# Three convolution steps on two images at a time: new orders for four engines, and GpSimd takes more of the inner columns

### What does this kernel compute?

```python
x = _L0_conv_ref(x, ...)          # attention block
for _ in range(3):
    t = relu(conv3x3(x, w1) + b1)
    x = x + (1 / 3) * (conv3x3(t, w2) + b2)
x = relu(x)
```

### Which lines change?

New orders within one iteration on all four engines, another assignment of PSUM pairs, and no skew: every call of an iteration belongs to g, but for one edge call that closes the one before. GpSimd now makes the inner pieces of x for both images and still those of h for image 1; VectorE keeps the inner pieces of h for image 0. Ahead of the first iteration VectorE makes the inner pieces of x for image 0 as before, now in another order. The new orders are given whole, the old ones stand in the listing above.

```diff
@@ -952,9 +952,9 @@
         NW, NC = 2, 4
         COUNT = B // 2 * STEPS
         PSUM_PAIR = {
-            (0, 0, 0): 3, (0, 0, 1): 0, (0, 0, 2): 2, (0, 0, 3): 1, (0, 1, 0): 0, (0, 1, 1): 3, (0, 1, 2): 1,
-            (0, 1, 3): 2, (1, 0, 0): 3, (1, 0, 1): 0, (1, 0, 2): 1, (1, 0, 3): 2, (1, 1, 0): 0, (1, 1, 1): 3,
-            (1, 1, 2): 1, (1, 1, 3): 2
+            (0, 0, 0): 2, (0, 0, 1): 3, (0, 0, 2): 0, (0, 0, 3): 1, (0, 1, 0): 2, (0, 1, 1): 3, (0, 1, 2): 0,
+            (0, 1, 3): 1, (1, 0, 0): 3, (1, 0, 1): 2, (1, 0, 2): 1, (1, 0, 3): 0, (1, 1, 0): 2, (1, 1, 1): 3,
+            (1, 1, 2): 0, (1, 1, 3): 1
         }
 
         xs, cols = top["xs"], top["cols"]
@@ -1072,18 +1072,16 @@
             eng.tensor_tensor(r[:, :, 2, :], even_odd[:, 0], even_odd[:, 1], ALU.add)
             eng.tensor_tensor(r[:, :, 3, :], even_odd[:, 1], even_odd[:, 0], ALU.subtract).then_inc(inner_done[i][c], 1)
 
-        def mix_h(eng, g, i, c, parts):
+        def mix_h(eng, g, i, c, part):
             eng.wait_ge(h_done[i][c], g + 1)
-            for part in parts:
-                part(eng, 1, i, c, h[i][:, CHUNK * c:CHUNK * (c + 1), :])
-
-        def mix_x(eng, g, i, c, parts):
+            part(eng, 1, i, c, h[i][:, CHUNK * c:CHUNK * (c + 1), :])
+
+        def mix_x(eng, g, i, c, part):
 
             if g + 1 == COUNT:
                 return
             wait(eng, x_added[i][c // 2], g + 1)
-            for part in parts:
-                part(eng, 0, i, c, image(g + 1, i)[:, CHUNK * c:CHUNK * (c + 1), :])
+            part(eng, 0, i, c, image(g + 1, i)[:, CHUNK * c:CHUNK * (c + 1), :])
 
...
@@ def pe_iteration (the old order is in the listing above) @@
             if steps[1]:
                 pe_edges(pe, g - 1, 1, 1, 1)
+            if steps[0]:
                 wait(pe, m1_out[0][1], turn(g - 1, 1))
                 wait(pe, m1_out[1][1], turn(g - 1, 1))
+                pe_products(pe, g, 0, 0, 2)
                 wait(pe, sums_done[0][1], turn(g - 1, 1))
                 wait(pe, sums_done[1][1], turn(g - 1, 1))
+                pe_products(pe, g, 0, 0, 3)
+                wait(pe, y_done[0][1][0], turn(g - 1, 1))
+                wait(pe, y_done[1][1][0], turn(g - 1, 1))
+                pe_products(pe, g, 0, 0, 0)
                 wait(pe, y_done[0][1][1], turn(g - 1, 1))
                 wait(pe, y_done[1][1][1], turn(g - 1, 1))
+                pe_products(pe, g, 0, 0, 1)
+                pe_edges(pe, g, 0, 0, 2)
+                pe_edges(pe, g, 0, 0, 3)
+                pe_edges(pe, g, 0, 0, 1)
+                pe_edges(pe, g, 0, 0, 0)
+                wait(pe, m1_out[0][0], turn(g, 0))
+                wait(pe, m1_out[1][0], turn(g, 0))
+                pe_products(pe, g, 0, 1, 2)
+                wait(pe, sums_done[0][0], turn(g, 0))
+                wait(pe, sums_done[1][0], turn(g, 0))
+                pe_products(pe, g, 0, 1, 3)
+                pe_edges(pe, g, 0, 1, 2)
+                pe_edges(pe, g, 0, 1, 3)
+                wait(pe, y_done[0][0][0], turn(g, 0))
+                wait(pe, y_done[1][0][0], turn(g, 0))
+                pe_products(pe, g, 0, 1, 0)
+                wait(pe, y_done[0][0][1], turn(g, 0))
+                wait(pe, y_done[1][0][1], turn(g, 0))
+                pe_products(pe, g, 0, 1, 1)
+                pe_edges(pe, g, 0, 1, 0)
+                pe_edges(pe, g, 0, 1, 1)
+                wait(pe, m1_out[0][1], turn(g, 0))
+                wait(pe, m1_out[1][1], turn(g, 0))
+                pe_products(pe, g, 1, 0, 3)
+                wait(pe, sums_done[0][1], turn(g, 0))
+                wait(pe, sums_done[1][1], turn(g, 0))
+                pe_products(pe, g, 1, 0, 2)
+                wait(pe, y_done[0][1][0], turn(g, 0))
+                wait(pe, y_done[1][1][0], turn(g, 0))
+                pe_products(pe, g, 1, 0, 1)
+                pe_edges(pe, g, 1, 0, 2)
+                pe_edges(pe, g, 1, 0, 3)
+                wait(pe, y_done[0][1][1], turn(g, 0))
+                wait(pe, y_done[1][1][1], turn(g, 0))
+                pe_products(pe, g, 1, 0, 0)
+                pe_edges(pe, g, 1, 0, 1)
+                pe_edges(pe, g, 1, 0, 0)
+                wait(pe, sums_done[0][0], turn(g, 1))
+                wait(pe, sums_done[1][0], turn(g, 1))
+                pe_products(pe, g, 1, 1, 2)
+                wait(pe, m1_out[0][0], turn(g, 1))
+                wait(pe, m1_out[1][0], turn(g, 1))
+                pe_products(pe, g, 1, 1, 3)
+                pe_edges(pe, g, 1, 1, 2)
+                pe_edges(pe, g, 1, 1, 3)
+                wait(pe, y_done[0][0][1], turn(g, 1))
+                wait(pe, y_done[1][0][1], turn(g, 1))
+                pe_products(pe, g, 1, 1, 0)
+                wait(pe, y_done[0][0][0], turn(g, 1))
+                wait(pe, y_done[1][0][0], turn(g, 1))
+                pe_products(pe, g, 1, 1, 1)
+                pe_edges(pe, g, 1, 1, 0)
+
@@ def act_iteration, new order @@
+        def act_iteration(act, g, steps):
             if steps[0]:
                 act_m1(act, g, 0, 0, 0)
                 act_m1(act, g, 0, 1, 0)
+                act_hidden(act, g, 0, 0)
+                act_hidden(act, g, 1, 0)
+                act_hidden(act, g, 0, 1)
+                act_m1(act, g, 0, 0, 1)
+                act_hidden(act, g, 1, 1)
+                act_m1(act, g, 0, 1, 1)
+                act_hidden(act, g, 1, 2)
+                act_hidden(act, g, 0, 3)
+                act_hidden(act, g, 0, 2)
+                act_hidden(act, g, 1, 3)
+                act_m1(act, g, 1, 0, 0)
+                act_m1(act, g, 1, 1, 0)
+                act_m1(act, g, 1, 0, 1)
+                act_m1(act, g, 1, 1, 1)
+            if steps[0]:
+                act_result(act, g, 0, 0)
+                act_result(act, g, 1, 0)
+                act_result(act, g, 0, 1)
+                act_result(act, g, 1, 1)
 
@@ def dve_iteration, new order @@
         def dve_iteration(dve, g, steps):
             if steps[0]:
+                dve_sums(dve, g, 0, 0, 0)
+                dve_sums(dve, g, 0, 1, 0)
+                dve_y(dve, g, 0, 0, 0, 1)
+                dve_y(dve, g, 0, 0, 0, 0)
+                dve_y(dve, g, 0, 1, 0, 1)
+                dve_y(dve, g, 0, 1, 0, 0)
+                mix_h(dve, g, 0, 0, inner)
+                mix_h(dve, g, 1, 0, outer)
+                mix_h(dve, g, 0, 1, inner)
+                mix_h(dve, g, 0, 1, outer)
                 dve_sums(dve, g, 0, 0, 1)
+                mix_h(dve, g, 1, 1, outer)
                 dve_sums(dve, g, 0, 1, 1)
                 dve_y(dve, g, 0, 0, 1, 0)
                 dve_y(dve, g, 0, 1, 1, 1)
                 dve_y(dve, g, 0, 1, 1, 0)
+                dve_y(dve, g, 0, 0, 1, 1)
+                mix_h(dve, g, 0, 0, outer)
+                mix_h(dve, g, 1, 2, outer)
+                mix_h(dve, g, 0, 2, inner)
+                mix_h(dve, g, 0, 2, outer)
+                mix_h(dve, g, 1, 3, outer)
+                mix_h(dve, g, 0, 3, inner)
+                mix_h(dve, g, 0, 3, outer)
+                dve_sums(dve, g, 1, 0, 0)
+                dve_sums(dve, g, 1, 1, 0)
+                dve_y(dve, g, 1, 0, 0, 1)
+                dve_y(dve, g, 1, 1, 0, 0)
+                dve_y(dve, g, 1, 0, 0, 0)
+                dve_x(dve, g, 0, 0)
+                dve_y(dve, g, 1, 1, 0, 1)
+                dve_x(dve, g, 1, 0)
+                mix_x(dve, g, 1, 1, outer)
+                mix_x(dve, g, 0, 1, outer)
+                dve_sums(dve, g, 1, 0, 1)
+                mix_x(dve, g, 1, 0, outer)
+                mix_x(dve, g, 0, 0, outer)
+                dve_sums(dve, g, 1, 1, 1)
+                dve_y(dve, g, 1, 0, 1, 0)
+                dve_y(dve, g, 1, 1, 1, 0)
+                dve_y(dve, g, 1, 1, 1, 1)
+                dve_x(dve, g, 1, 1)
+                dve_y(dve, g, 1, 0, 1, 1)
+                dve_x(dve, g, 0, 1)
+                mix_x(dve, g, 1, 2, outer)
+                mix_x(dve, g, 0, 2, outer)
+                mix_x(dve, g, 0, 3, outer)
+                mix_x(dve, g, 1, 3, outer)
 
         def pool_iteration(pool, g, steps):
-            if steps[1]:
-                mix_x(pool, g - 1, 1, 2, (inner,))
-                mix_x(pool, g - 1, 1, 3, (inner,))
-                mix_x(pool, g - 1, 1, 1, (inner,))
-                mix_x(pool, g - 1, 1, 0, (inner,))
             if steps[0]:
-                mix_h(pool, g, 1, 3, (inner,))
-                mix_h(pool, g, 1, 2, (inner,))
-                mix_h(pool, g, 1, 1, (inner,))
-                mix_h(pool, g, 1, 0, (inner,))
+                mix_h(pool, g, 1, 0, inner)
+                mix_h(pool, g, 1, 1, inner)
+                mix_h(pool, g, 1, 2, inner)
+                mix_h(pool, g, 1, 3, inner)
+                mix_x(pool, g, 0, 1, inner)
+                mix_x(pool, g, 0, 0, inner)
+                mix_x(pool, g, 1, 1, inner)
+                mix_x(pool, g, 1, 0, inner)
+                mix_x(pool, g, 1, 2, inner)
+                mix_x(pool, g, 0, 2, inner)
```

(39 more changed lines are left out.)

### What does the profiler show before the change?

The page is one execution under the profiler, slowest core; times in us unless marked ns, Lnnn a source line. Parts: engine busy times, 40 slices in busy tenths (PEclk is TensorE's granted clock), DMA queues, the critical chain, the costliest instruction groups (busy, mean ns, idle before and its releaser), DMA issues. The chain is left out here.

```text
span 1263.3 us, 20220 instructions
## 1 busy us (share of the span) xinstructions
PE 1163.3 (92%) x6594; PEld 618.0 (49%) x6594; DVE 1113.2 (88%) x1609; ACT 647.6 (51%) x1518; POOL 353.6 (28%) x296
## 2 busy tenths in 40 slices
PE   3169999999999999999995999999999999999994
PEld 2156776776677677667752333333333333333331
DVE  4648999999999999999995699999999999999994
ACT  1356777778777777877751223323322522342331
POOL 3112322322232232123223223332333233332330
PEclk9989999999999999999997899999999999999997
DMA  7000111111110111111000000003000300020003
GB/s 295 25 26 24 29 27 34 27 27 32 27 31 25 33 25 27 31 28 32 9 18 9 1 1 1 1 1 67 1 1 1 68 1 1 1 51 17 1 1 67
DMA packets 87508, 35.34 MB, mean 28 GB/s; under 512 B 70209, under 2 KB 86850, under 8 KB 86930
## 3 DMA queue, kind: packets, MB, share of 16 engines
q1 hardware_dynamic: 85634, 33.81, 10.0%
q0 software_dynamic: 768, 0.33, 0.1%
q10 hardware_dynamic: 1040, 0.35, 0.1%
HBM read 26.09 MB, written 8.39 MB: 27 GB/s over the span
## 5 line engine op out<-in xcount | busy, mean ns | idle before, releaser
L1012 PE MATMUL acc<-mixed,cwp 128*128 128x512 f32 x768 | 365.2, 613 | 11.4 <-DVE mixed L1073 10.8
L1030 ACT ACTIVATE y<-acc,cols 128x1024 f32<-128x1024 f32 x96 | 109.9, 1200 | 295.6 <-PE acc L1022 294.6
L1012 PEld LDWEIGHTS acc<-mixed,cwp 128*128 128x128 f32 x768 | 136.0, 191 | 238.7 <-issue 233.0
L1022 PE MATMUL acc<-mixed,cwp 64*64 64x512 f32 x1536 | 195.0, 606 | 4.6 <-DVE mixed L1066 4.6
L769 POOL TENSOR_TENSOR rstd<-var,half 128x8 f32<-128x8 f32 x32 | 80.2, 2506 | 382.0 <-DVE var L733 382.0
L485 DVE TENSOR_TENSOR prod<-qkv 128x1024 f32<-128x1024 f32 x128 | 155.6, 1218 | 3.9 <-DVE qkv L675 1.5
L495 DVE TENSOR_TENSOR prod<-attn,qkv 128x1024 f32<-128x1024 f32 x128 | 153.1, 1215 | 0.0
L521 PE MATMUL b<-consts,prod 128*128 128x128 f32 x1024 | 139.2, 281 | 1.2 <-DVE prod L485 1.0
L1046 DVE TENSOR_TENSOR y<-y,acc 128x512 f32<-128x512 f32 x192 | 120.7, 677 | 21.2 <-PE acc L1022 20.3
L1038 DVE TENSOR_TENSOR y<-y,acc 128x512 f32<-128x512 f32 x192 | 118.5, 675 | 13.1 <-ACT y L1030 11.2
L540 PE MATMUL b<-consts,prod 128*128 128x128 f32 x1024 | 128.8, 273 | 0.8 <-DVE var L733 0.3
(11 more groups left out here) (165 smaller groups left out, 1634.4 us busy)
## 6 DMA issues: line engine op xcount, KB each, us to landing
xs<-in_x SPq DMA_DIRECT2D x4, 2048.0 KB, 16.4
xa<-in_x SPq DMA_DIRECT2D x32, 256.0 KB, 2.7
xr<-in_x SPq DMA_DIRECT2D x64, 128.0 KB, 2.7
out_y<-xs SPq DMA_DIRECT2D x32, 256.0 KB, 4.6
cw<-in_L_conv_w POOLq DMA_DIRECT2D x2, 144.0 KB, 4.1
consts<-in_consts ACTq DMA_DIRECT2D x1, 192.0 KB
group<-in_consts SPq DMA_DIRECT2D x1, 64.0 KB
w1n<-in_L_conv_w ACTq DMA_DIRECT2D x1, 64.0 KB
```

The source lines that it names most:

```text
L1012: pe.matmul(psum[PSUM_PAIR[v, q, j]][i][:, :, :], weights(v, i, j).rearrange("p n o -> p (n o)"), mixed[v][i][:, s0:s0 + WIDE, j, :], star ...
L1022: m = pe.matmul(psum[PSUM_PAIR[v, q, j]][i][out, :, :], edge_weights(v, i, j)[rows, :], mixed[v][i][rows, s0 + near:s0 + near + WIDE, j, : ...
L1030: act.activation(pairs(y[i][q][:, :, :]), m1, ACT.Identity, bias=cols[:, (6, 8)[v]:(7, 9)[v]]).then_inc(m1_out[i][q], 1)
```

### How fast was the old version?

| | before |
|---|---|
| time, median of 3 runs | 1265.24 us (1265.09 to 1265.44) |
| profiled execution: its time / its span | 1265.25 / 1263.3 us |
| first matmul of the convolutions | 695.98 us |
| one iteration, from one run of 24 edge matmuls (starts 862.88) to the next (908.31) | 45.43 us |
| 1000 to 1080 us: TensorE, VectorE, GpSimd busy | 79.16, 77.98, 23.61 of 80 us |
| granted TensorE clock, 760 to 1160 us | 1.00 |

### Faster or slower?

Change in run time: -1.6%.

| | before | after |
|---|---|---|
| time, median | 1265.34 us (1265.09 to 1266.8, 4 runs) | 1244.65 us (1243.6 to 1245.66, 4 runs) |
| ratio, 95% interval | | 0.9836 (0.9824 to 0.9848) |
| span of the profiled execution | 1263.3 us | 1242.5 us |
| TensorE / VectorE / GpSimd busy | 1163.3 / 1113.2 / 353.6 us | 1147.9 / 1104.6 / 417.1 us |
| first matmul of the convolutions | 695.98 us | 687.58 us |

The change made the kernel 1.6% faster. The two traces divide the 20.8 us of the span at two marks that both kernels have: the first run of 32 edge matmuls, behind the same 16 product matmuls, and the end of the last matmul. Up to the first mark 6.8 us are gone, between the marks (538.9 and 529.7 us) 9.2 us, and behind the second (18.6 and 13.8 us) 4.8 us. The granted TensorE clock is no part of the 9.2 us: from 710 to 1220 us it was 1.00 in both.

A forecast was written before the change was run, and what follows sets the result against it. The prediction took TensorE to bound the convolutions, with VectorE close behind. From 1265.2 us it took 13 for fewer turns and 3 for the start, and added 1 for stalls: 1250 us, range 1240 to 1261.

The forecast's parts named there:

- Turns of TensorE between the 128x128 and the 64x64 shape: TensorE's steady iterations: ten pairs of runs become seven, each costing 0.37 us beyond its work, saving 13 us in twelve iterations.
- The start: Pipeline start: the first matmul waits for only the first four inner chunks, not nearly all of x, saving some 3 us.
- The wait for GpSimd: After the update of x, GpSimd's eight half pieces stall TensorE 0.1 us each, 1 us in all.
- the prediction's strongest contrary case: GpSimd and VectorE delay each other; TensorE waits 2 us more per iteration, 24 us, giving 1273 us; slower overall had 0.07.
- VectorE's relief: VectorE gives eight pieces per iteration, 5.3 us, to GpSimd; part comes back as stretched pieces, and little more gain follows.

### Why was the prediction right, and where its sum was not?

The measured cause: 10.8 us of the 20.7 came from the two ends of the convolutions and not from the steady order; the kernel before with only the first pieces reordered (those made ahead of the first iteration) and the last relus and stores reordered took 1254.3 us. The other 9.9 us are those of the steady order. It has three fewer pairs of runs of matmuls per iteration (a pair is a run of 128x128 ones and one of 64x64 ones), worth 13 us of TensorE's time, and longer waits give 3.8 us of it back. With the three pairs put back in the new kernel it took 1254.0 us, which is the time of the mended ends alone.

The prediction of 1250 us (1240 to 1261) named the mechanism of the steady order rightly. That its number was 5 us off and not more is in part luck: of the two ends it had 3 us instead of 11.6, of the waits 1 us instead of 3.8, and these misses partly cancel.

- Turns of TensorE between the 128x128 and the 64x64 shape: forecast 0.37 us for a pair, 13 us for 36 pairs. Right. Splitting three pairs per iteration again in the new kernel raised TensorE's busy time by 13.3 us. A run of either shape costs 0.16 to 0.21 us beyond its work in the trace before. By the Trainium skill's page "TensorEngine Tiling (Array Packing)", section "Key Properties", a change of tiling mode drains TensorE. This trace agrees that each change of shape costs time.
- The start: forecast 3 us. The first run of 64x64 matmuls came 6.8 us earlier. The mechanism was right, the size was not: no row had given the 3 us. The first matmul had waited 10.8 us for a chain on VectorE that held all but the last pieces of x, and it now waits 2.5 us, and 1.5 us more behind its first two instructions.
- The end: no term at all. This is the step that failed. The sum counted iterations and the start, and never asked in what order the two halves of the last images are finished. Before, the half that was finished last was the one whose relus and stores were asked for first; from the last matmul to the end it took 18.6 us, now 13.8.
- The wait for GpSimd: forecast 1 us in all, by holding its 8 pieces for half 0 of the images against 11 us of other work of TensorE (8 pieces at 0.8 us are 6.4 us, not the 7 it gave; that changes nothing). The wait came at half 1, where the 64x64 matmuls need chunk 2 of both images behind only 16 instructions of 128x128, 7.1 us: 1.04 us idle in each of eleven iterations, 11.4 us, against 4.6 us idle at the same place before. It is what the prediction's strongest contrary case named, at half of its size (2 us per iteration). In the old orders, handing the inner pieces of x of image 0 to GpSimd, with nothing else changed, made the kernel 10.9 us slower by such a wait, 1.64 us in each iteration.
- VectorE's relief: forecast 5.3 us per iteration, "part" of which comes back. Most came back: 58.4 us of pieces went, 8.6 us of busy time. With the pieces put back on VectorE in the new kernel its busy time rose by 18.4 us and the kernel took 1250.8 us, so the relief does pay, 6.2 us, in the new order; in the old one it did not.

The idle times do not close the sum between the two marks, the first run of 64x64 matmuls and the last matmul: 9.2 us were gained there, and 13.3 less 6.8 us of more idle time is 6.5. Read from start to start, they do. Before, an idle time of 0.42 us (a wait for VectorE's outer piece of x) lay inside a run of 64x64 matmuls and cost 0.64 us, 7.0 in eleven iterations, and three waits for a piece of h from GpSimd cost 0.43 to 0.45 us each, 1.3 together. After, the idle time of 1.04 us, the wait for GpSimd, cost 1.10 us, 12.1 in all. So the waits grew by 12.1 - 8.3 = 3.8 us. An iteration without that wait became 1.08 us shorter, three pairs at 0.36 us, 13.0 us in twelve, and 13.0 - 3.8 = 9.2.

Why the relief comes back is in the timeline, here of the kernel before:

```profile
691.95 0.83 DVE L1072 TENSOR_TENSOR mixed<-xs 128x256 f32<-128x256 f32 x1
692.46 0.79 POOL L1072 TENSOR_TENSOR mixed<-xs 128x256 f32<-128x256 f32 x1
...
695.08 0.41 DVE L1072 TENSOR_TENSOR mixed<-xs 128x256 f32<-128x256 f32 x1
```

A piece of 256 elements takes 0.41 us on VectorE alone and 0.83 us beside GpSimd, GpSimd's 0.61 alone and 1.06 beside VectorE's outer pieces. VectorE's additions of PSUM to y, with only one operand in SBUF, took 677 and 675 ns in the mean before and 681 and 679 after, with GpSimd busy 63.5 us more. The Trainium skill's page "SBUF — State Buffer", section "SBUF: two separate sides", says that a VectorE instruction with two SBUF inputs and a GpSimd instruction that reads SBUF exclude each other, the one that starts first holding the ports for its whole length. This trace agrees on both kinds.

### What carries over to other kernels?

Read the two ends of a pipelined stage apart from its steady period, and ask of the last tiles in which order they are finished and in which order the next engines ask for them: here the two ends were worth 10.8 us and the steady order 9.9. Price GpSimd's help by the busy time that VectorE loses, not by the pieces handed over, and look for the one matmul that needs GpSimd's piece soonest. An order of TensorE that groups equal array shapes is worth its turns, less what the waits behind it grow. Read what a wait costs from the start of one run to the start of the next: inside a run of one shape an idle time of 0.42 us cost 0.64.

### What did the runs show that was not expected?

- Splitting three runs per iteration again in the new kernel cost 9.4 us of time where it added 13.3 us to TensorE's busy time: the wait for GpSimd shrank from 1.04 to 0.68 us in each iteration. A stream that is shortened on one engine meets the next chain earlier.
- Handing the inner pieces of x of image 0 to GpSimd had opposite signs in two orders: 10.9 us slower in the old ones, 6.2 us faster in the new ones.
- In the new orders with the inner pieces of x of image 0 left to VectorE, its outer pieces of x took 753 ns in the mean against 1028 ns with the hand-over, though nothing about them was changed; in the old orders they took 841.
